# Another order of the small jobs in two attentions, and of one rounding step in two feed-forward layers

### What is the reference?

```python
x = x + attn_a(layernorm(x))      # layernorm inside too, rotary q and k, causal mask
x = x + ffn(layernorm(x))
x = x + attn_b(layernorm(x))      # scores = q @ k.T * scale + pos_bias[:, i - j + L - 1]
x = x + ffn(layernorm(x))

def attn(x):                      # per batch row and head
    probs = softmax(scores)
    out = (probs @ v) @ Wo + bo

def fp4_linear(x, w):
    return einsum(fp4_quant_dequant(x), fp4_quant_dequant(w))
def ffn(x):
    return fp4_linear(silu(fp4_linear(x, w_gate)) * fp4_linear(x, w_up), w_down)
```

### What does the change do?

The list of jobs has other steps for five jobs in both attentions: the output product of the second half goes from step 14 to 12, the projections (`item`) 2 and 3 from 12 and 16 to 13 and 15, the second turn of the maxima from 18 to 17, and projection 0 from 26 to 28. In the feed-forward slot of a first tile, `z_round` (two VectorE instructions) stands straight behind `z_add`, ahead of `h_add`. A DRAM tensor `bias_parts` is declared and handed over, and nothing reads or writes it.

```diff
@@ JOBS
         (7, "out", 0, -1),
         (9, "turn_max", (1, 0), 0),
         (11, "turn_o", (0, 0), 0),
-        (12, "item", 2, 1),
-        (14, "out", 1, -1),
-        (16, "item", 3, 1),
-        (18, "turn_max", (1, 1), 0),
+        (12, "out", 1, -1),
+        (13, "item", 2, 1),
+        (15, "item", 3, 1),
+        (17, "turn_max", (1, 1), 0),
         (19, "turn_o", (0, 1), 0),
         (20, "value", 0, 1),
         (21, "value", 1, 1),
         (22, "turn_z", 0, 2),
         (23, "turn_z", 1, 2),
         (25, "turn_max", (0, 0), 1),
-        (26, "item", 0, 2),
         (27, "turn_o", (1, 0), 0),
+        (28, "item", 0, 2),
         (30, "item", 1, 2))
@@ feed_forward, VectorE's slot
                 if c == 0 and has(t, 0, 2 * (pairs - 2)):
                     z_add(i + 1)
+                    z_round(i + 1)
                 if c == 1 and has(t, 1, 2 * (pairs - 3) + 1):
                     z_norm_stats(i + 2)
                 if has(t, 0, NTOK - 1):
                     h_add(t)
-                if c == 0 and has(t, 0, 2 * (pairs - 2)):
-                    z_round(i + 1)
@@ build
+    bias_parts = nc.dram_tensor("bias_parts", (NPART, H, 2 * L), BF16, kind="Internal").ap()
...
-                  {"bv": io["b_bv"], "bo": io["b_bo"], "bias": io["b_bias"]})
+                  {"bv": io["b_bv"], "bo": io["b_bo"], "bias": io["b_bias"], "bias_parts": bias_parts})
```

### What does the profiler show before the change?

One profiled execution on the slowest core, in us unless ns is written; L12 is line 12 of the kernel. 1 busy time (PEld: TensorE's weight loads), 2 busy tenths in 40 slices (PEclk: granted clock), 3 DMA queues, 4 the chain that ended last, 5 costly groups with the idle time before them and its releaser, 6 DMA issues. The chain is left out here.

```text
span 3911.5 us, 59522 instructions
## 1 busy us (share of the span) xinstructions
PE 3321.3 (85%) x16554; PEld 1774.6 (45%) x16554; DVE 2585.4 (66%) x5778; ACT 2054.3 (53%) x2985; POOL 979.5 (25%) x1116
## 2 busy tenths in 40 slices
PE   3889898888888899998588888888888877799999
PEld 1344444444443576676233333333333333566766
DVE  5456555555553899997366656566666663799997
ACT  2344444444443333332288878888888887233333
POOL 3345444445441222222110110011101100122222
PEclk9789888899897899999688989798899996899999
DMA  3454544544541111111533333333333330111111
GB/s 111 114 139 128 148 124 124 148 124 131 143 112 55 37 47 46 43 48 50 171 100 91 100 87 105 98 87 105 107 91 100 93 100 25 41 47 42 48 46 40
DMA packets 257677, 351.13 MB, mean 90 GB/s; under 512 B 25808, under 2 KB 148560, under 8 KB 257616
## 3 DMA queue, kind: packets, MB, share of 16 engines
q1 hardware_dynamic: 247376, 333.61, 30.3%
q10 hardware_dynamic: 10240, 16.79, 1.7%
HBM read 180.43 MB, written 150.99 MB: 85 GB/s over the span
## 5 line engine op out<-in xcount | busy, mean ns | idle before, releaser
L652 DVE CUSTOM_DVE_ANT_0 b_s_ps<-b_s_ps,b_table 128x512 f32<-128x512 f32 x1024 | 690.2, 716 | 401.2 <-PE b_s_ps L913 383.7
L646 DVE TENSOR_REDUCE a_top<-a_s_ps 128x2 f32<-128x256 f32 (+3 forms) x512 | 422.5, 825 | 341.7 <-PE a_s_ps L922 338.8
L784 ACT ACTIVATE a_probs<-a_st_ps 128x1024 f32<-128x1024 f32 (+3 forms) x512 | 348.2, 700 | 479.2 <-PE a_st_ps L943 457.3
L784 ACT ACTIVATE b_probs<-b_st_ps 128x1024 f32<-128x1024 f32 x512 | 519.7, 1015 | 152.0 <-PE b_st_ps L943 150.4
L773 ACT ACTIVATE b_st_ps<-b_table 128x1024 f32<-128x1024 f32 x512 | 526.3, 1028 | 14.3
L913 PE MATMUL b_s_ps<-b_k_stack,b_q_stack 48*128 48x512 f32 x1024 | 258.9, 502 | 221.4 <-DVE b_top L652 207.9
L1375 PE MATMUL f_down<-wd_t,f_h_t 128*128 128x256 f32 x1536 | 356.3, 382 | 5.9 <-DVE f_x_out L1249 4.2
L1352 PE MATMUL f_gate<-wgu_t,f_z_t 128*128 128x352 f32 x1024 | 350.5, 465 | 3.0 <-ACT f_z_t L1295 3.0
L1145 POOL TENSOR_TENSOR f_h_dq<-f_h_q,f_h_scale 128x704 f32<-128x704 f32 x128 | 177.7, 1388 | 688.4 <-DVE f_h_q L1223 688.4
L1356 PE MATMUL f_up<-wgu_t,f_z_t 128*128 128x352 f32 x1024 | 348.5, 463 | 0.0
L960 PE MATMUL b_o_ps<-b_probs,b_values 128*32 128x512 f32 x2048 | 333.6, 730 | 0.0
(11 more groups left out here) (170 smaller groups left out, 5166.5 us busy)
## 6 DMA issues: line engine op xcount, KB each, us to landing
qk_rows<-a_parts SPq DMA_DIRECT2D x192, 256.0 KB
qk_rows<-b_parts SPq DMA_DIRECT2D x192, 256.0 KB
a_q_stack<-qk_rows SPq DMA_DIRECT2D x128, 192.0 KB
a_k_stack<-qk_rows SPq DMA_DIRECT2D x128, 192.0 KB
b_q_stack<-qk_rows SPq DMA_DIRECT2D x128, 192.0 KB, 3.9
b_k_stack<-qk_rows SPq DMA_DIRECT2D x128, 192.0 KB, 3.9
a_swapped<-a_plain ACTq DMA_DIRECT2D x128, 128.0 KB, 3.8
a_x_in<-in_x SPq DMA_DIRECT2D x16, 512.0 KB, 6.4
```

Of the source, the lines that this page charges most:

```text
L646: dve.tensor_reduce(out=top[:, g, :].rearrange("p (f c) -> p f c", f=2)[:, :, col], in_=s_ps[:, :, 0:keys_of(qt)], op=ALU.max, axis=AX.X)\
L652: ins = dve.tensor_tensor_reduce(out=s_ps[:, f, :], in0=s_ps[:, f, :], in1=table[:, HT * t + 2 * hp + f, P * qt:P * qt + L], scale=1.0, sc ...
L784: act.activation(probs[:, ko % 2, 2 * pr:2 * pr + 2, first:L], st_ps[s % 2][:, :, first:L], ACT.Exp, scale=SCALE if rotary else 1.0).then_ ...
```

### How long did it take before?

| what | value |
|---|---|
| median of 3 runs | 3928.29 us (3906.46 to 3947.19) |
| profiled execution's own time, its span | 3913.23 us, 3911.5 us |
| mean granted TensorE clock | 0.895 of full speed |
| busy share: PE, DVE, ACT, POOL | 85%, 66%, 53%, 25% |
| attention a's share of the span (from the 40 slices) | about the first 13 slices of 97.8 us |
| attention b's share | about slices 19 to 33 |
| mean of one exponential group in attention a (ACT) | 700 ns |
| one plain score block's maxima in attention b (DVE), two instructions | 716 ns each |

### What was predicted before the run?

Attentions: TensorE in order, each step lasting its own work or VectorE's maxima, whichever is longer; feed-forward: VectorE sets the pace. Sum: 3928 + 17 + 48 - 27 - 14 = 3952 us, range 3890 to 4010.

### Faster or slower?

| | before | after |
|---|---|---|
| median | 3921.55 us (3906.46 to 3947.19, 4 runs) | 3977.53 us (3968.9 to 3988.74, 4 runs) |
| profiled execution, span | 3911.5 us | 3979.9 us |
| busy share PE, DVE, ACT, POOL | 85%, 66%, 53%, 25% | 83%, 65%, 52%, 25% |

A forecast was written before the change was run, and what follows sets the result against it.

The forecast's parts named there:

- ScalarE held by the sine product: Attention a: ScalarE's swap waits for VectorE's sine product; TensorE waits about 2 and 1 us at the pairs, 48 us slower.
- The cosine product as a second holder: Rotary projections: second projection's bias also waits for GpSimd's cosine of the first, 1.3 us in 32 pairs, making 3994 us.
- Emptied steps that no longer cover the maxima: Attention a, step 14: about 1.4 us a row lost, 0.4 won at projection 0; 1.0 net, 17 us in 16 rows.
- Attention b: Jobs' wait behind turned maxima there is not followed by another; about a quarter of 102.7 us idle, 27 us, won.
- Feed-forward: Both layers: z's rounding fills the wait ahead of h's sum; 14 us won after a little new latency.
- 65 us (48 and 17): Attention a's forecast loss: 48 us of TensorE waits at the projection pairs, 17 us net from moved and emptied steps.
- a base of 3928 us: Whole kernel: the time from which the forecast sum starts, before its terms are added and taken off.

### Why was the prediction near, and too low?

The change made the kernel slower by 1.4% (ratio 1.0138, 1.0075 to 1.02; 3977.53 us against 3921.55). The forecast was 3952 us, within 3890 to 4010, with "within 1%" as the likeliest class (0.48) and "slower by over 1%" next (0.37). The time lay in the range; by its median it falls into the next class, though the interval reaches down to 1.0075. The forecast had the direction and the mechanism right and the size too small.

The main cause is in attention a: the projections of a pair stand 2 steps apart instead of 4, while VectorE's sine product of a projection comes 4 steps behind it, and ScalarE's swap of the pairs of the next projection, which writes the buffer that the sine product reads, one step behind that one. ScalarE therefore waits at step s for VectorE's work of step s + 1, and its exponentials, which TensorE needs, stand behind that wait: 103.6 us of it in 30 waits, none before. With a second buffer for the swapped pairs, and not a step moved, attention a fell from 1391.9 to 1314.6 us and the whole from 3977.5 to 3900.6; with a second buffer for the biased projection too, to 1292.9 and 3868.0. With the list of before in attention a alone the whole took 3843.2 us. At the old distance the two buffers changed TensorE's idle time there by 0.5 us (202.8 to 202.3), so the idle time that they gave back was made by the new distance.

Point by point:

- **ScalarE held by the sine product: forecast 48 us, too small.** This is the step of the prediction that was mis-sized. The stalls were put at 2 us and 1 us in a row; the row shown has 3.35 and 3.05, and over attention a TensorE's waits for exponentials rose by 73.4 us (22.2 to 95.6). The sum had scores, maxima, sine product and exponentials in it, and left out the swap's own issue, 1.1 us of ScalarE's time behind the sine product, at both pairs. By the timeline this is 2.2 of the 3.4 us that were short in a row; the rest was not taken apart. The two buffers took 70.3 us of TensorE's idle time away (290.7 to 220.4).
- **TensorE's clock: not in the sum.** Of the 121.1 us that attention a lost, 90.1 are idle time and 31.0 are the same matmuls taking longer (mean granted clock 0.87, then 0.83). In the 4.5 us behind a stall of 3.35 us the clock was 0.50, the lower of its two levels (1.2 and 2.4 GHz), where it was 0.97 before, and a matmul of scores took 0.73 us instead of 0.45. The Trainium skill, "TensorE: Matmul & The Clock Gate", section "What's actually happening", says that "the default state is throttled, and activity releases the throttle"; the slow matmuls right behind the stall agree with it. How much of the 31.0 us the stalls brought is not shown: the kernel before had 0.59 over 4.2 us behind a wait of 1.06 us, and with both buffers and the output product back in step 14, where no wait for exponentials was longer than 0.6 us, the stage's clock was 0.83 as well.
- **The cosine product as a second holder: named as the way to a slower end, at 1.3 us in each of 32 pairs; partly true.** ScalarE waited for it 14 times, 24.0 us in all. In the row shown the wait lay in the shadow of the sine product's: the biased projection was ready at 754.64 us, and the sine product, for which the swap waited next, ended at 756.10. With both buffers TensorE's idle time was 6.1 us lower than with the swapped pairs' alone, and the second buffer spared a wait for the swap's DMA too. The time fell by 33 us (3900.6 to 3868.0), more by clock than by idle.
- **Emptied steps that no longer cover the maxima: forecast 17 us net, right as idle time.** The waits for row maxima rose by 43.1 us, and the jobs' waits for turned maxima, 26.1 us, went: 17.0 net. With both buffers the new list had 18.1 us more idle time than the old one (220.4 against 202.3). As time it can't be told from the clock: with both buffers on either list, attention a took 1292.9 and 1295.4 us. With both buffers, putting the output product back over step 14's maxima lowered the idle time by 19.4 us and still took 3886.6 us against 3868.0.
- **Attention b: forecast 27 us won, the trace has 40.2, but by another way.** The forecast held that a wait taken from the jobs there is not followed by another. The jobs' waits for the turned maxima, 38.7 us of TensorE's idle time (26.8 and 11.9), are gone; 24.4 us came back as waits for row maxima and for exponentials (12.2 each), and the idle time fell by 10.0 us only (304.9 to 294.9). The other 30.2 us are faster matmuls, which the sum did not have. The five other kernels with the new list there agree: 294 to 301 us idle, 1126 to 1141 us of matmuls against 1172 in the one trace of before. Why the matmuls were faster is open. The prediction did not see VectorE's wait for the store of the output either, 24.0 us in 13 rows, which went too.
- **Feed-forward: forecast 14 us won, measured 12.5** (5.3 and 7.2). The rounding of z fills the wait for h's square, whose idle time fell from 10.7 to 2.7 us in the first layer.

That the forecast came within 25.5 us is in part luck. It had a loss of 24 us; the medians are 56.0 us apart, the two traces 68.4. Attention a was 56 us worse than its 65 us (48 and 17). What hid a part of that is 13 us more won in attention b, by a clock that the sum did not have, and a base of 3928 us that was 6.7 us above the later median. Two terms of the sum are off by 1 us against their own working, and cancel: 1.0 us in 16 rows is 16, and a quarter of 102.7 is 26.

### What carries over to other kernels?

In a software pipeline with a fixed lag for each stage, two jobs that share a buffer may stand no nearer than the lag of its last reader less the lag of its next writer; nearer than that, an earlier step of one engine waits for a later step of another, and everything in order behind it waits as well. Here that is 4 - 1 = 3 steps for the swapped pairs; 4 and 2 were run, 3 was not. So when jobs are moved, write down for each shared buffer which step frees it and which step takes it, or pay for a second buffer: here the two buffers brought TensorE's idle time in attention a from 290.7 to 220.4 us, where the old list has 202.8. A gain that is read as "this wait goes" should be set against what the emptied step then waits for: in attention a the 1.50 us wait made room for one of 1.06, and in attention b 24.4 of 38.7 us came back under other names.

### What did the runs show of the hardware?

TensorE's granted clock moved these times as much as the waits did. The same 6498 matmuls of attention a were busy for 1062 to 1115 us in the seven traces, at mean granted clocks of 0.83 to 0.87, and the longest of them belongs to the kernel with about the least idle time (201.0 us). With the list of before in attention a and both buffers, four runs went from 3843.8 us at a clock of 0.904 to 3894.9 at 0.885. Two traces with the list of before in attention a, without and with the buffers, have 202.8 and 202.3 us of idle time and lengths of 1265.2 and 1295.4 us. An estimate from these two is that a single trace's stage length is good to some 30 us here; the idle time of the stage is the better number for a change of order. Whether the order of the work brought the low clock in the kernel with 201.0 us of idle time was not tried.
